# One pass of the second feed-forward product after all of the first, instead of two passes with the first interleaved

**Profile.** One profiled execution on the slowest core, in us unless ns is written; L12 is line 12 of the kernel. 1 busy time (PEld: TensorE's weight loads), 2 busy tenths in 40 slices (PEclk: granted clock), 3 DMA queues, 4 the chain that ended last, 5 costly groups with the idle time before them and its releaser, 6 DMA issues.

```text
span 7780.7 us, 77844 instructions; the slowest of 8 cores (7721.6 to 7780.7 us)
## 1 busy us (share of the span) xinstructions
PE 4022.6 (52%) x23562; PEld 1829.6 (24%) x23976; DVE 3946.4 (51%) x7242; ACT 2112.9 (27%) x2881; POOL 418.5 (5%) x744
## 2 busy tenths in 40 slices
PE   2311565455465556455455466564554656545554
PEld 1100232122122223222222223221222223212222
DVE  2123465566452456565562356565654256556654
ACT  1312333222221233222221233222221233322222
POOL 0110000000000000000000000000000000000000
PEclk6655777677677778677677778676777778767777
DMA  7433121355462122255454122253446022244455
GB/s 191 153 109 103 62 87 68 112 156 164 134 204 96 56 76 79 92 163 152 147 184 140 41 77 79 75 176 129 157 155 201 33 72 79 68 132 157 159 163 180
DMA packets 405129, 945.05 MB, mean 121 GB/s; under 512 B 48496, under 2 KB 48752, under 8 KB 399984
## 3 DMA queue, kind: packets, MB, share of 16 engines
q1 hardware_dynamic: 324144, 646.39, 27.7%
q0 software_dynamic: 80576, 293.65, 10.7%
HBM read 725.94 MB, written 220.20 MB: 122 GB/s over the span
## 4 chain that ended last, share of the span: by engine, by line
DVE 35%; PE 26%; DMA 21%; ACT 10%; issue 6%; SPq 1%; DVEq 0%; ACTq 0%; POOL 0%; POOLq 0%
DMA w2s<-w2q_s 11%; PE ps L507 6%; PE ps L770 4%; DVE ctmp L539 4%; DVE ctmp L536 4%; PE ps L1015 4%; DVE hsf L524 3%; DVE maxb L561 3%; DVE negb L564 3%; DMA pstgh<-w1t 2%; DVE qtmp L974 2%; PE ps L728 2%; PE ps L652 2%; DMA pstgh<-w2t 2%; PE ps L1115 2%
## 5 line engine op out<-in xcount | busy, mean ns | idle before, releaser
L1015 PE MATMUL ps<-hqall,w2s 128*128 128x512 bf16 x1988 | 791.8, 547 | 1080.6 <-DMA w2s<-w2q_s 723.7
L507 PE MATMUL ps<-XQ2T,w1s 128*128 128x512 bf16 x3872 | 1072.3, 423 | 92.1 <-DVE hsf L524 69.5
L542 ACT ACTIVATE ctmp<-ctmp,convb 128x512 f32<-128x512 f32 x512 | 369.7, 722 | 1722.9 <-DVE ctmp L539 1722.3
L1015 PEld LDWEIGHTS ps<-hqall,w2s 128*128 128x128 bf16 x2048 | 215.8, 120 | 1634.9 <-issue 1601.8
L995 ACT ACTIVATE hqall<-qi,noffbc 128x512 bf16<-128x512 int32 x512 | 369.5, 722 | 790.6 <-DVE qi L987 790.1
L1115 PE MATMUL ps<-hqall,w2s 128*128 128x512 bf16 x2020 | 499.9, 389 | 108.2 <-DMA w2s<-w2q_s 61.9
L507 PEld LDWEIGHTS ps<-XQ2T,w1s 128*128 128x128 bf16 x4096 | 391.2, 104 | 529.0 <-issue 231.1
L524 DVE TENSOR_TENSOR hsf<-ps,sxinvb 128x512 f32<-128x512 f32 x512 | 354.7, 693 | 298.6 <-PE ps L507 280.6
L551 POOL DMA_DIRECT2D hs_s<-ctmp x512 | 276.9, 541 | 3813.4 <-ACT ctmp L542 3763.8
L536 DVE SCALAR_TENSOR_TENSOR ctmp<-hsf,convw,ctmp 128x512 f32<-128x512 f32 x512 | 384.7, 751 | 140.1 <-ACT ctmp L533 126.6
L513 DVE TENSOR_TENSOR hsf<-ps,sxinvb 128x1 f32<-128x1 f32 x512 | 80.8, 158 | 733.5 <-PE ps L500 720.1
(11 more groups left out here) (176 smaller groups left out, 5017.1 us busy)
## 6 DMA issues: line engine op xcount, KB each, us to landing
w2s<-w2q_s SPq DMA_DIRECT2D x1024, 256.0 KB, 3.7
w1s<-w1q_s SPq DMA_DIRECT2D x512, 256.0 KB, 3.1
hs_s<-ctmp POOLq DMA_DIRECT2D x512, 256.0 KB, 2.9
hsr<-hs_s SPq DMA_DIRECT2D x512, 256.0 KB, 3.8
xstage<-x SPq DMA_DIRECT2D x128, 512.0 KB, 3.9
pstgh<-w1t POOLq DMA_DIRECT2D x32, 1024.0 KB, 7.5
pstgh<-w2t POOLq DMA_DIRECT2D x32, 1024.0 KB, 6.4
x_s<-x2buf POOLq DMA_DIRECT2D x64, 512.0 KB, 2.9
```

Of the source, the lines that this page charges most:

```text
L507: Tn(lambda e, cd=cd, stw=stw, t0=t0: e.matmul(ps[:, 3584:4096], stw[:, cd * 128:(cd + 1) * 128], XQ2T[:, cd * XQW + 1 + t0: cd * XQW + 1 ...
L1015: Tn(lambda e, c=c, ce=ce: e.matmul(ps[:, ce * 512:(ce + 1) * 512], w2stage[c % 4][:, ce * 128:(ce + 1) * 128], hqall[:, c * 512:(c + 1) * ...
```

**Old kernel.**

- time, median of 3 runs: 7799.45 us (7781.68 to 7831.91)
- profiled execution, its time: 7782.25 us
- span of its slowest core (core 6): 7780.7 us
- TensorE matmuls busy: 4022.6 us (52%)
- VectorE busy: 3946.4 us (51%)
- ScalarE busy: 2112.9 us (27%)
- moved by DMA: 945.05 MB, mean 121 GB/s
- mean granted TensorE clock, core 6: 0.726 of full speed

**Task.**

```python
def act_quant(x):
    scale = 127.0 / jnp.clip(jnp.max(jnp.abs(x), axis=-1, keepdims=True), 1e-05)
    return jnp.clip(jnp.round(x * scale), -128, 127) / scale

def ffn(x, w1, conv_w, conv_b, w2):         # x: (32, 2048, 1024), hidden 4096
    h = bit_linear(x, w1)                   # act_quant(x) @ weight_quant(w1)
    h = depthwise_conv1d(h.transpose(0, 2, 1), conv_w, conv_b)   # 3 taps
    h = jax.nn.silu(h.transpose(0, 2, 1))
    return bit_linear(h, w2)                # the maximum runs over all 4096

x = layernorm(x + attention(x, Wq, Wk, Wv))
x = layernorm(x + ffn(x, w1, conv_w, conv_b, w2))
```

**Patch.** All chunks that are left are emitted before the first block of the second product (`pump(10 ** 9, dummies=True)`), and none among it. The second product makes all 1024 output columns in one pass, in all eight banks of PSUM; w2 is loaded once for a block, and only two quantised chunks are kept at a time (`hq0`, `hq1`), so that a chunk's cast waits for the matmuls two chunks before. Adding the rounding constant (`f2_magic`) goes from VectorE to ScalarE. The transposes back use banks 6 and 7.

```diff
-    hqall = AT("hqall", [128, NH * 512], BF16, oH)
+    hqb = [AT("hq0", [128, 512], BF16, oF + 14336),
+           AT("hq1", [128, 512], BF16, oF + 15360)]
...
-        def pump_until(jj):
-            while ffn1_ready and ffn1_ready[0][0] <= jj:
-                pump(1, dummies=True)
-            pump_drain()
-
+        pump(10 ** 9, dummies=True)
+        pump_drain()
...
         for j in range(NBL):
-            pump_until(j)
...
             def f2_magic(c):
-                t_sm2[(j, c)] = Vc(lambda e, c=c: e.tensor_scalar(
-                    qtmp[c % 2][:, :], qtmp[c % 2][:, :], MAGIC, None, OP.add),
-                    waits=[t_tt2[(j, c)]])
+                t_sm2[(j, c)] = Sc(lambda e, c=c: e.activation(
+                    qtmp[c % 2][:, :], qtmp[c % 2][:, :], AF.Identity,
+                    bias=magicbc[:, 0:1]), waits=[t_tt2[(j, c)]])
...
             def f2_cast(c):
                 w = [t_i322[(j, c)]]
-                if j > 0:
-                    w.append(t_f2B[(j - 1, c)])
+                if (j, c - 2) in t_f2mm:
+                    w.append(t_f2mm[(j, c - 2)])
...
-                for ce in range(4):
+                for ce in range(ND):
                     Tn(lambda e, c=c, ce=ce: e.matmul(
                         ps[:, ce * 512:(ce + 1) * 512],
-                        w2stage[c % 4][:, ce * 128:(ce + 1) * 128],
-                        hqall[:, c * 512:(c + 1) * 512],
+                        w2stage[c % 4][:, ce * 128:(ce + 1) * 128], hqb[c % 2][:, :],
                         start=(c == 0), stop=(c == NH - 1)),
                         waits=wmm2 if ce == 0 else ())
...
-                    f2_mmA(c - 1)
-                    if c % 4 == 1:
-                        pump(1)
+                    f2_mm(c - 1)
...
-            for c in range(NH):
-                f2_mmB(c)
-                if c % 2 == 0:
-                    pump(1)
```

More of the change, by code:

```diff
@@ L225, in build_program @@
             AT("qi32_1", [128, 512], I32, oF + 12288)]
-    oH = 0 if oL >= NH * 1024 else region_end_a
-    hqall = AT("hqall", [128, NH * 512], BF16, oH)
-    region_end_a = max(region_end_a, oH + NH * 1024)
+    hqb = [AT("hq0", [128, 512], BF16, oF + 14336),
+           AT("hq1", [128, 512], BF16, oF + 15360)]
     w2stage = [AT(f"w2s{k}", [128, ND * 128], BF16, oF + 16384 + 2048 * k)
@@ L882, in build_program @@
             continue
-        def pump_until(jj):
-            while ffn1_ready and ffn1_ready[0][0] <= jj:
-                pump(1, dummies=True)
-            pump_drain()
+        pump(10 ** 9, dummies=True)
+        pump_drain()
+        assert not ffn1_ready
         t_tt2 = {}
@@ L892, in build_program @@
         t_ldh = {}
-        t_f2A = {}
-        t_f2B = {}
+        t_f2mm = {}
         t_y2T_ev = {}
@@ L992, in f2_cast, with f2_mm @@
                 w = [t_i322[(j, c)]]
-                if j > 0:
-                    w.append(t_f2B[(j - 1, c)])
+                if (j, c - 2) in t_f2mm:
+                    w.append(t_f2mm[(j, c - 2)])
                 t_hq[(j, c)] = Sc(lambda e, c=c: e.activation(
-                    hqall[:, c * 512:(c + 1) * 512], qi32[c % 2][:, :], AF.Identity,
+                    hqb[c % 2][:, :], qi32[c % 2][:, :], AF.Identity,
                     bias=noffbc[:, 0:1]), waits=w)
-            def f2_mmA(c):
+            def f2_mm(c):
                 stw = w2stage[c % 4]
                 if c >= 4:
-                    wst = [t_f2A[(j, c - 4)]]
+                    wst = [t_f2mm[(j, c - 4)]]
                 elif j > 0:
-                    wst = [t_f2B[(j - 1, NH - 4 + c)]]
+                    wst = [t_f2mm[(j - 1, NH - 4 + c)]]
                 else:
@@ L1013, in f2_mmA @@
                     wmm2.append(P.tok("sv"))
-                for ce in range(4):
+                for ce in range(ND):
                     Tn(lambda e, c=c, ce=ce: e.matmul(
                         ps[:, ce * 512:(ce + 1) * 512],
-                        w2stage[c % 4][:, ce * 128:(ce + 1) * 128],
-                        hqall[:, c * 512:(c + 1) * 512],
+                        w2stage[c % 4][:, ce * 128:(ce + 1) * 128], hqb[c % 2][:, :],
                         start=(c == 0), stop=(c == NH - 1)),
                         waits=wmm2 if ce == 0 else ())
-                t_f2A[(j, c)] = P.inc_last("tensor", "tv")
+                t_f2mm[(j, c)] = P.inc_last("tensor", "tv")
             for cp in range(3):
@@ L1033, in build_program @@
                     f2_cast(c - 1)
-                    f2_mmA(c - 1)
-                    if c % 4 == 1:
-                        pump(1)
-            wyA = [t_f2A[(j, NH - 1)]]
-            for ce in range(4):
+                    f2_mm(c - 1)
+            wy2 = [t_f2mm[(j, NH - 1)]]
+            for ce in range(ND):
                 t_hi = Sc(lambda e, ce=ce: e.copy(
                     hi2[:, ce * 512:(ce + 1) * 512], ps[:, ce * 512:(ce + 1) * 512]),
-                    waits=wyA if ce == 0 else ())
+                    waits=wy2 if ce == 0 else ())
                 Vc(lambda e, ce=ce: e.scalar_tensor_tensor(
@@ L1045, in build_program @@
                     waits=[t_hi])
-            t_y2evA = [P.tok("sv"), P.tok("vv")]
-            def y2t_q(q, wbank):
+            t_y2ev = [P.tok("sv"), P.tok("vv")]
+            for q in range(4):
                 i = j * 4 + q
                 par = q % 2
+                pc = 3072
                 xr = x2rd[par]
@@ L1058, in y2t_q @@
                     xr[:, :], d_x2[i * 128:(i + 1) * 128, :]), waits=wldx)
-                wtt = list(wbank)
+                wtt = [t_y2ev]
                 if q >= 1:
                     wtt.append(t_y2T_ev[i - 1])
-                elif (i - 4) in t_y2T_ev:
-                    wtt.append(t_y2T_ev[i - 4])
                 for ce in range(ND):
-                    Tn(lambda e, ce=ce, q=q: e.matmul(
-                        ps[:, 2048 + ce * 128: 2048 + (ce + 1) * 128],
+                    Tn(lambda e, ce=ce, q=q, pc=pc: e.matmul(
+                        ps[:, pc + ce * 128: pc + (ce + 1) * 128],
                         hi2[:, ce * 512 + q * 128: ce * 512 + (q + 1) * 128],
@@ L1079, in y2t_q @@
                     wev2.append(t_outs[i - 2])
-                t_y2T_ev[i] = Vc(lambda e, q=q, xr=xr, ob=ob: e.scalar_tensor_tensor(
-                    ob[:, :], ps[:, 2048:3072], scale2tm[:, q:q + 1], xr[:, :],
+                t_y2T_ev[i] = Vc(lambda e, pc=pc, q=q, xr=xr, ob=ob: e.scalar_tensor_tensor(
+                    ob[:, :], ps[:, pc:pc + 1024], scale2tm[:, q:q + 1], xr[:, :],
                     OP.mult, OP.add), waits=wev2, inc="vv")
-                pr = par
+                pr = q % 2
                 Vc(lambda e, ob=ob, pr=pr: e.bn_stats(st12[pr][:, 0:6], ob[:, 0:512]))
```

**After the run.**

| | before | after |
|---|---|---|
| time, median of 10 runs each | 7793.55 us | 6880.59 us |
| span of the slowest core in the profiled execution | 7780.7 us | 6873.4 us |
| TensorE matmuls busy | 4022.6 us (52%) | 3983.1 us (58%) |
| ScalarE busy | 2112.9 us (27%) | 2452.2 us (36%) |
| moved by DMA | 945.05 MB | 810.81 MB |

A forecast was written before the change was run, and what follows sets the result against it. VectorE's evictions (4.14 us, taken as 4.4) were to pace the chunks in front, weight and activation loads (2.15 us, taken as 2.2) the single pass: 298 + 4 x 117 = 766 us a sequence for 960, about 7030; predicted 7040, range 6920 to 7190.

The forecast's parts named there:

- Chunks among the passes are dearer than alone: Second product, blocks 0 to 2 of the last sequence: 66 interleaved chunks cost 353 us, 5.3 each; in front 4.4 each.
- the chunk stage: In front of the second product: 66 chunks at 4.4 us, 290 us, plus 8 for filling and draining, 298 a sequence.
- The block term: Second product in one pass: 32 chunks 70 us for 109, a block 113, about 117 with a start-up; four a sequence.
- the sum (7030 us): Whole kernel: 298 + 4 x 117 = 766 us a sequence for 960, 194 less; four sequences 776 less.
- 353 - 298: Per sequence: 353 us is what blocks 0 to 2 took over three bare blocks; 298 is the chunks moved in front.
- 4 x 35: Four blocks of a sequence, each going from a bare 152 us to about 117 with the second product in one pass.
- The moved addition: Second product's single pass: ScalarE's added pass (0.7 us) and VectorE's removed one stay under 2.2 us a chunk.
- The slower case: TensorE stays at the lower clock: eight matmuls 3.8 us, 997 us a sequence, about 7950 us; chance of slower 0.02.

**Why the direction was right and the size too small.**

**The main cause of the 913 us.** Two parts add up, and the larger is the single pass. With the chunks alone moved in front of the second product, and its two passes kept, the kernel took 7476.82 us, ratio 0.9526: 370 us. The other 544 us come with the single pass; measured together, that kernel and the kernel after with only its moved addition put back are 595 us apart. With two passes and the chunks in front TensorE was idle 606 us in the second product's matmuls, 445 of them in the first pass, mostly waiting for weights; in the single pass it is idle 211 us. The matmuls of the former second pass now run where the first pass waited, and a block's pass over its chunks takes 72.5 us of TensorE's busy and idle time for two of 67.2 and 42.7.

**Chunks among the passes are dearer than alone: right, but not for the reason given alone.** The prediction read 5.3 us a chunk from the longer blocks, and held that the order on VectorE and TensorE makes one product wait for the other. The trace before shows such waits, and a third party: the queue that issues the loads. It waited 109 us of a 157 us first pass for VectorE to free a buffer, and the weights stood behind that wait. With the activations' loads alone moved to GpSimd's queue the kernel before took 7440.91 us (ratio 0.9536), as large a gain as moving the chunks, though the order on VectorE and TensorE was kept. A chunk then cost 4.2 us on average (869.9 us of blocks for 591 bare), as much as in front. So without that one link chunks among the passes cost no more than in front, though VectorE still waits there for TensorE: 2.58 + 1.41 us at one chunk of a first pass, for 6.23 + 1.41. The prediction had not seen the link. The Trainium skill, page "DMA: Bandwidth & Descriptors", section "Anatomy of one DMA — SWDGE (gpsimd) path", states of a DMA issued by GpSimd that DMA engines do not wait on semaphores and that the wait happens on the issuing sequencer before dispatch. The trace agrees for SyncE's loads: in 7 us of such a wait the DMA engines were busy 1%.

**Where a chunk costs what.** Against four bare blocks of 591 us (the two-pass kernel with the chunks in front), a chunk in the last sequence cost 5.6 us on average among both passes (960.5 us of blocks; in one first pass, eight chunks cost 11 each), 4.2 in front of them (278.7 us for 66), and 3.5 in the second pass alone (823.7 us of blocks), where the whole kernel took 7252.68 us, ratio 0.9238. Interleaving in itself was no loss. But all eight banks are used by the single pass, so no chunk can run beside it as the kernel is laid out, and its 34 to 37 us for each of a sequence's four blocks outweigh the 0.7 us for each of its 66 chunks (46 us).

**The first term that was mis-sized: the chunk stage.** The prediction took 4.4 us a chunk, to "allow for some time at the lower clock", and 8 us to fill and drain: 298 us. It measured 278.7. TensorE ran in part at the lower clock, with a mean granted clock of 0.80, but VectorE sets the pace (busy 263 of 287 us): the period stayed at 4.14 us, was 4.52 where a chunk's matmuls ran at the lower clock, and had a mean of 4.23. The filling and draining was paid before too, in the 20 us between attention and the first block: the last eviction starts 11.6 us before the first block there, and 11.7 after the change. That is about 19 us a sequence, 77 in all.

**The second: the block.** The prediction took 152 us for a bare block and 70 for 32 chunks in one pass instead of 109 in two, came to 113, and added about 4 for a start-up: 117. A block took 113 (451.5 / 4). The 4 us were added to a block that already held its own start-up. That the 113 itself came out is in part luck: the pass took 72.5 us, with the wait in front of its first matmul, for the 70, and the 152 is the kernel's last block, which holds the end as well. Four bare blocks in a row took 591 us, 148 each. The block term makes 16 us a sequence, 66 in all. The two terms make 143 of the 150 us between the sum (7030 us) and the result, and only together do they put the result under the range, whose lower end was 6920.

**By parts.** The forecast gave 55 us a sequence to moving the chunks (353 - 298) and 140 to the single pass (4 x 35). The last sequences measured 91 (960.5 - 278.7 - 591) and 139.5 (591 - 451.5). So the single pass was sized right, and moving the chunks too small: 19 of the missing 36 us lie in the chunk stage, the other 17 in the bare blocks, four of which take 591 us and not 608.

**The moved addition: right.** The addition of the rounding constant, moved from VectorE to ScalarE, was to stay under the pace of the pass. With the addition put back on VectorE the kernel took 6881.84 us (ratio 0.8781, 0.8727 to 0.8834), for 6880.59 (0.8828, 0.8803 to 0.8854).

**The slower case did not come near.** The forecast's way to a slower kernel had TensorE at the lower clock throughout. The dense pass had a granted clock of 0.95, and its 4096 matmuls took 950 us busy. In two passes with the chunks in front they took 1152, at 0.81 to 0.86 in the first passes of the last sequence and 0.93 to 0.96 in the second ones: here the pass that waits less also multiplies faster, 12.6 us a block. The prediction took 1.89 us for a chunk's eight matmuls, a row at the higher clock; 950 / 512 is 1.86.

**The halved weight traffic by itself is the smaller part of the single pass.** With the loads left out of the second of two passes, and the chunks in front, the kernel took 7361.49 us (ratio 0.9366, for 0.9526 with them): 125 us of the single pass's 544 to 595.

**Open.** Whether an early load of the weights would bring the single pass below 72 us a block was not tried; 131 us of its 211 idle us in the kernel still end with weights. Nor were the activations' loads moved to GpSimd's queue in the kernel after, where the load queue still waits 14 us of a 72 us pass for VectorE.

**What to carry to other kernels.**

When two passes over the same data each leave an engine idle, look at what the merged pass would wait for: here, with no chunks in it, the first pass had 28 us of idle TensorE in 67, and the merged pass with the second one's matmuls takes only 72.5. Before work is interleaved with a stage, look at what the stage's load queue waits for: one load that waits for the slow engine holds all those behind it. And when a stage is priced from a bare stage of the same trace, its start and end are in it already, and are not added again.

**What the runs showed of the hardware that was not expected.**

- In the kernel before, a load that waited for VectorE held every load behind it on SyncE's queue: 9.8 us without an issue around one chunk, and a DMA share of 0.01 in 7 of them. The Trainium skill, page "DMA: Bandwidth & Descriptors", section "Issuing engines are not separate DMA queues", says that issuing from several engines saves only the issuing time, usually small. Here the issues last 0.32 us each, yet moving the activations' loads to GpSimd gained 4.6%, and TensorE's wait for weights in the first pass fell from 865 to 7 us: what it saved was the waiting in order.
- The mean granted clock of TensorE in the second product was 0.75 in a first pass of the kernel before, where TensorE was idle 40% of the time, 0.81 to 0.86 in the last sequence's first passes of the kernel with two passes and the chunks in front, where it was busy 39 to 41 of 62 or 63 us, and 0.95 in the single pass, where it was busy 60 of 72 us. The two levels are 1.2 and 2.4 GHz; eight matmuls of 512 columns took 3.57 to 3.76 us at the lower and 1.89 at the higher.
